# A token mixer on one core: projections in five passes with stacked high and low parts, and a token stage without its loop

**Profile.** How to read it: one execution, slowest core, us unless ns; L and a number is a source line. 1 busy time by engine, 2 the same in 40 slices (tenths; PEclk the granted TensorE clock), 3 DMA queues, 4 the chain that set the end, 5 groups by cost and what they waited for, 6 DMA issues and landing times. The chain is left out here.

```text
span 1744.1 us, 33029 instructions
## 1 busy us (share of the span) xinstructions
PE 1608.9 (92%) x10462; PEld 1501.7 (86%) x10462; DVE 1212.2 (70%) x2597; ACT 998.2 (57%) x2275; POOL 479.1 (27%) x645
## 2 busy tenths in 40 slices
PE   5199999999999999899999999999967777999998
PEld 4199999999999999799999999999967776888886
DVE  2468999897989898887776676777511114888886
ACT  0187787777777777645555555555401113677776
POOL 0012323333323233310000000000000003899987
PEclk9599999999999999899999999999989999999999
DMA  5852444444444433145444444444499997999996
GB/s 162 275 183 103 176 176 175 175 174 175 174 175 169 167 121 131 58 158 166 163 152 155 155 151 159 158 162 153 133 231 257 259 259 219 300 305 306 301 308 213
DMA packets 176635, 331.17 MB, mean 190 GB/s; under 512 B 11225, under 2 KB 81853, under 8 KB 174623
## 3 DMA queue, kind: packets, MB, share of 16 engines
q1 hardware_dynamic: 175775, 328.65, 59.0%
q10 hardware_dynamic: 768, 1.48, 0.4%
HBM read 222.77 MB, written 106.63 MB: 189 GB/s over the span
## 5 line engine op out<-in xcount | busy, mean ns | idle before, releaser
L1267 PE MATMUL psum<-wf_parts,xT_hi 128*128 128x388 f32 x1568 | 328.8, 352 | 0.8 <-ACT xT_hi L749 0.8
L1267 PEld LDWEIGHTS psum<-wf_parts,xT_hi 128*128 128x128 f32 x1568 | 270.2, 191 | 1.2 <-ACT xT_hi L749 1.2
L970 DVE TENSOR_TENSOR xT_lo<-psum,xT_hi 128x1024 fp32r<-128x1024 f32 x196 | 238.0, 1214 | 34.4 <-ACT xT_hi L749 34.2
L1255 PE MATMUL psum<-ident,patch 128*128 128x128 f32 x1568 | 208.3, 277 | 47.0 <-DVE patch L364 47.0
L1294 PE MATMUL psum<-win_hi,xn_hi 96*128 96x384 f32 (+3 forms) x800 | 248.9, 311 | 0.4 <-DVE xn_lo L1082 0.4
L1296 PE MATMUL psum<-win_hi,xn_lo 96*128 96x384 f32 (+3 forms) x800 | 246.0, 307 | 0.0
L1295 PE MATMUL psum<-win_lo,xn_hi 96*128 96x384 f32 (+3 forms) x800 | 244.4, 305 | 0.0
L749 ACT ACTIVATE xT_hi<-psum 128x1024 fp32r<-128x1024 f32 x196 | 201.0, 1025 | 72.9 <-PE psum L1255 72.7
L1255 PEld LDWEIGHTS psum<-ident,patch 128*128 128x128 f32 x1568 | 172.5, 142 | 50.8 <-issue 36.0
L1270 PE MATMUL psum<-wf_parts,xT_lo 128*128 128x194 f32 x1568 | 204.0, 272 | 0.0
L1270 PEld LDWEIGHTS psum<-wf_parts,xT_lo 128*128 128x128 f32 x1568 | 204.0, 192 | 0.0
(11 more groups left out here) (144 smaller groups left out, 3063.7 us busy)
## 6 DMA issues: line engine op xcount, KB each, us to landing
band<-in_x SPq DMA_DIRECT2D x12, 6048.0 KB, 20.6
toep<-padded_filter SPq DMA_DIRECT2D x48, 540.8 KB
gates<-gate SPq DMA_DIRECT2D x50, 448.0 KB, 2.5
gy<-gates SPq DMA_DIRECT2D x50, 448.0 KB, 5.4
hin<-h_tokens SPq DMA_DIRECT2D x50, 390.0 KB, 3.6
hb<-h_tokens SPq DMA_DIRECT2D x50, 390.0 KB, 5.4
x_short<-short SPq DMA_DIRECT2D x50, 384.0 KB, 4.0
x_proj<-proj SPq DMA_DIRECT2D x100, 192.0 KB, 2.1
```

The source lines that it names most:

```text
L970: nc.vector.tensor_tensor(xT_lo[ww % 2][:, :, :].rearrange("p c b -> p (c b)"), ps[:, k:k + 2, :].rearrange("p k b -> p (k b)"), xT_hi[ww ...
L1255: last = nc.tensor.transpose(ps[:, 2 * (ww % 2) + c // 4, 128 * (c % 4):128 * (c % 4) + 128], patch[PATCH_SLOT[ww]][:, 128 * c:128 * c + 1 ...
L1267: nc.tensor.matmul(o, hi[:, c, :], wf_parts[:, c, :], start=(c == 0), stop=False)
```

**Timings so far.**

| | before |
|---|---|
| timed runs, median | 1758.14 us |
| the profiled execution's own time | 1745.97 us |
| its span | 1744.1 us |
| TensorE products, busy | 1608.9 us (92%) |
| VectorE, busy | 1212.2 us (70%) |
| ScalarE, busy | 998.2 us (57%) |
| GpSimd, busy | 479.1 us (27%) |
| token stage, about | 90 to 731 us |
| projection stage, about | 731 to 1262 us |
| convolution stage, about | 1262 to 1400 us |
| mixing stage, about | 1400 to 1744 us |

**Computes.**

```python
h = layernorm(patchify(concat([x] + shifts(x)))) * gamma + beta) @ W + b      # 196 tokens, 192 features
h = concat([cls_tok, h])                                                      # 197 tokens
xn = layernorm(h)
x_short = depthwise_conv3(xn, w_short) + b_short
x_proj, z_proj, v1, v2 = split(xn @ w_in + b_in, 4)                           # w_in: 192 x 768
conv = long_conv(x_proj, sin_basis @ w_filt + b_filt)
h = h + (conv * v1 * v2 * silu(z_proj) + x_short) @ w_out + b_out
h = h + tree(layernorm(h), weights_in, weights_out)                           # 21 nodes, 10 steps
```

**Modification.** In the projection stage the features are split into 128 and 64 instead of 96 and 96. The second part's transpose is doubled (columns 128 to 191 twice), so that its high part stands on partitions 0 to 63 and its low part on 64 to 127 of one tile, `xb_pair`. A third tile, `xb_one`, holds the high part of those 64 features again and two rows of ones. Each product is then a sum of five passes, of 128, 128, 128, 128 and 66 rows. The normalisation goes from VectorE to GpSimd, which also copies the doubled columns; ScalarE writes `xb_one`. The short convolution, its store and its load, and the output projection use parts of 128 and 64, with two transfers where there was one. The weights are loaded and split in the new layout. In the token stage all fourteen bands are written out, on every engine.

```diff
-PART = (HALF, HALF)
+PART = (128, DIM - 128)
+NBIAS = 2
+KTOK = (128, 128, 128, 128, PART[1] + NBIAS)
+KMIX = (128, PART[1] + 1)
...
     def bands(eng, tile):
 
-        for hh in range(3):
-            tile(hh, hh % 2, hh // 2, hh == 0, False)
-        with eng.Fori(0, (GRID - 4) // 2) as j:
-            tile(2 * j + 3, 1, j + 1, False, False)
-            tile(2 * j + 4, 0, j + 2, False, False)
-        tile(GRID - 1, 1, (GRID - 1) // 2, False, True)
+        for hh in range(GRID):
+            tile(hh, hh % 2, hh // 2, hh == 0, hh == GRID - 1)
...
+            def norm(i, s, turn):
+                hold(pool, hin_loaded[s], 16 * (turn + 1))
+                if not (isinstance(i, int) and i < 2):
+                    hold(pool, xnT_in_psum, 2 * (i - 1))
+                for q in range(QUAD):
+                    ins = nc.gpsimd.tensor_scalar(xn[s][:, q, 0:DIM], hin[s][:, q, 0:DIM], hin[s][:, q, DIM:DIM + 1],
+                                                  hin[s][:, q, DIM + 1:DIM + 2], ALU.subtract, ALU.mult)
+                ins.then_inc(xn_normed, 1)
+                hold(pool, xn_normed, i + 1)
+                nc.gpsimd.tensor_copy(xn[s][:, :, DIM:], xn[s][:, :, 128:DIM]).then_inc(xn_ready, 1)
...
             def step2(i, s, turn, on):
                 if on(-1):
+                    norm(i + 1, 1 - s, turn + (1 if s == 1 else 0))
                     hold(pool, xnT_ready, 2 * i + 2)
                     hold(pool, short_ready, 2 * i)
                     nc.gpsimd.tensor_copy(xnT[1 - s][:, :, 0:2, :], xnT[s][:, :, QUAD:QUAD + 2, :]).then_inc(halo_ready, 1)
...
-                        nc.scalar.activation(xn_hi[s][0:HALF, hf, :], xnT[s][:, hf, 2:2 + QUAD, :], ACT.Copy).then_inc(xn_hi_ready, 1)
+                        nc.scalar.activation((xa_hi, xb_pair)[hf][s][:, :], xnT[s][:, hf, 2:2 + QUAD, :], ACT.Copy).then_inc(xn_hi_ready, 1)
+                    nc.scalar.activation(xb_one[s][0:PART[1], :], xnT[s][0:PART[1], 1, 2:2 + QUAD, :], ACT.Copy).then_inc(xb_one_ready, 1)
...
-                    for hf in range(2):
+                    for hf, (p0, out_lo) in enumerate(((0, xa_lo), (PART[1], xb_pair))):
                         dve.wait_ge(xn_hi_ready, 2 * i + hf + 1)
...
-                        nc.vector.tensor_tensor(xn_lo[s][0:HALF, hf, :], xnT[s][:, hf, 2:2 + QUAD, :].rearrange("p l b -> p (l b)"),
-                                                xn_hi[s][0:HALF, hf, :].bitcast(F32), ALU.subtract).then_inc(xn_lo_ready, 1)
+                        nc.vector.tensor_tensor(out_lo[s][p0:128, :], xnT[s][p0:128, hf, 2:2 + QUAD, :].rearrange("p l b -> p (l b)"),
+                                                (xa_hi, xb_pair)[hf][s][p0:128, :].bitcast(F32), ALU.subtract).then_inc(xn_lo_ready, 1)
...
-            def split3(o, lhs, rhs, hf_list=(0, 1)):
-
-                for hf in hf_list:
-                    (ah, al), (bh, bl) = lhs(hf), rhs(hf)
-                    nc.tensor.matmul(o, ah, bh, start=(hf == 0), stop=False)
-                    nc.tensor.matmul(o, ah, bl, start=False, stop=False)
-                    last = nc.tensor.matmul(o, al, bh, start=False, stop=(hf == 1))
+            def stacked(o, lhs, rhs):
+
+                for k in range(len(KTOK)):
+                    last = nc.tensor.matmul(o, lhs(k), rhs(k), start=(k == 0), stop=(k == len(KTOK) - 1))
                 return last
+
+            def weights(c0, c1):
+
+                rows = (wa_hi, wa_lo, wa_hi, wb_hi, wb_lo)
+                return lambda k: rows[k][0:KTOK[k], c0:c1]
...
-                            last = nc.tensor.transpose(ps[0:HALF, hf, 128 * q:128 * q + 128],
-                                                       xn[s][:, q, hf * HALF:(hf + 1) * HALF], ident[:, :])
+                            last = nc.tensor.transpose(ps[:, hf, 128 * q:128 * q + 128], xn[s][:, q, 128 * hf:128 * hf + 128], ident[:, :])
...
+                    rows = (xa_hi[p], xa_hi[p], xa_lo[p], xb_pair[p], xb_one[p])
+
+                    def tok(q0, q1):
+                        return lambda k: rows[k][0:KTOK[k], 128 * q0:128 * q1]
...
                         for q in range(2):
-                            last = split3(ps[:, 2 + 3 * pr_ + q, 0:2 * DIM], tok(2 * pr_ + q),
-                                          lambda hf: (win_hi[0:K[hf], hf, DIM:3 * DIM], win_lo[0:K[hf], hf, DIM:3 * DIM]))
+                            last = stacked(ps[:, 2 + 3 * pr_ + q, 0:2 * DIM], tok(2 * pr_ + q, 2 * pr_ + q + 1), weights(DIM, 3 * DIM))
...
             def load_sh(i):
                 s = i % SHS
-                sp.dma_start(sh[s][0:HALF, :, :], short_scr[:, :, QUAD * i + 1:QUAD * i + 1 + QUAD, :].rearrange("p h l b -> p h (l b)"))\
+                sp.dma_start(sh[s][:, 0, :], short_scr[0:128, QUAD * i + 1:QUAD * i + 1 + QUAD, :].rearrange("p l b -> p (l b)"))\
+                    .then_inc(sh_loaded[s], 16)
+                sp.dma_start(sh[s][0:PART[1], 1, :], short_scr[128:DIM, QUAD * i + 1:QUAD * i + 1 + QUAD, :].rearrange("p l b -> p (l b)"))\
                     .then_inc(sh_loaded[s], 16)
```

More of the change, by code:

```diff
@@ L118, in build @@
     zeros = fixed.take("zeros", [128, ROWF])
-    w_out_sb = fixed.take("w_out_sb", [HALF + 1, 2, DIMN])
+    w_out_sb = fixed.take("w_out_sb", [128, 2, DIMN])
     node_out = fixed.take("node_out", [128, QUAD, DIM])
     node_inT = fixed.take("node_inT", [HALF, 2, NODEX])
-    taps = fixed.take("taps", [HALF, 2, 3])
-    taps_b = fixed.take("taps_b", [HALF, 2])
+    node_inP = fixed.take("node_inP", [128, 2, NODEX])
+    taps = fixed.take("taps", [128, 2, 3])
+    taps_b = fixed.take("taps_b", [128, 2])
     half_neg = fixed.take("half_neg", [128, 16])
@@ L169, in build @@
     filt_p = pr2.take("filt_pad", [HALF, 2, GPADW])
-    nodes = pr2.take("nodes", [NODEX, DIM])
+    nodes = pr2.take("nodes", [NODEX, DIM + PART[1]])
     node_m = pr2.take("node_mean", [NODEX, 1])
@@ L176, in build @@
     r2 = Region(big)
-    win = r2.take("win", [HALF + 1, 2, 3 * DIM + DIMN])
-    win_hi = r2.take("win_hi", [HALF + 1, 2, 3 * DIM + DIMN], F32R)
-    win_lo = r2.take("win_lo", [HALF + 1, 2, 3 * DIM + DIMN], F32R)
-    hin = [r2.take(f"hin{s}", [128, QUAD, HCOL]) for s in range(2)]
[L181 to L184, removed]
+    NWIN = 3 * DIM + DIMN
+    once = Region(big)
+    win = once.take("win", [128, 2, NWIN])
+    win_b = once.take("win_b", [PART[1] + NBIAS, NWIN])
+    win_bh = once.take("win_bh", [PART[1] + NBIAS, NWIN], F32R)
+    xnT = [r2.take(f"xnT{s}", [128, 2, QUAD + 2, 128]) for s in range(2)]
+    xa_hi = [r2.take(f"xa_hi{s}", [128, QUAD * 128], F32R) for s in range(2)]
+    assert once.at <= r2.at
+    wa_hi = r2.take("wa_hi", [128, NWIN], F32R)
+    wa_lo = r2.take("wa_lo", [128, NWIN], F32R)
+    wb_hi = r2.take("wb_hi", [128, NWIN], F32R)
+    wb_lo = r2.take("wb_lo", [PART[1] + NBIAS, NWIN], F32R)
+    hin = [r2.take(f"hin{s}", [128, QUAD, HCOL]) for s in range(2)]
+    xn = [r2.take(f"xn{s}", [128, QUAD, DIM + PART[1]]) for s in range(2)]
+    assert r2.at <= big + 4 * BAND * PITCH
+    xa_lo = [r2.take(f"xa_lo{s}", [128, QUAD * 128], F32R) for s in range(2)]
+    xb_pair = [r2.take(f"xb_pair{s}", [128, QUAD * 128], F32R) for s in range(2)]
+    xb_one = [r2.take(f"xb_one{s}", [PART[1] + NBIAS, QUAD * 128], F32R) for s in range(2)]
     silu = [r2.take(f"silu{p}", [128, 2, DIM]) for p in range(2)]
@@ L187, in build @@
     gate = [r2.take(f"gate{s}", [128, QUAD, DIMN]) for s in range(2)]
-    short = [r2.take(f"short{s}", [HALF, 2, QUAD * 128]) for s in range(2)]
+    short = [r2.take(f"short{s}", [128, 2, QUAD * 128]) for s in range(2)]
     proj = [r2.take(f"proj{s}", [HALF, 2, QUAD, 128]) for s in range(2)]
@@ L211, in take_sh @@
     def take_sh(s):
-        sh[s] = r4.take(f"sh{s}", [HALF + 1, 2, QUAD * 128])
+        sh[s] = r4.take(f"sh{s}", [128, 2, QUAD * 128])
     def take_hb(s):
@@ L249, in build @@
     LATE_STEPS = 3
-    BIAS_STEP = 15
+    BIAS_STEP = 20
     carried = S("carried")
@@ L437, in _ @@
                 .then_inc(pads_stored, 16)
[L438 to L444, removed]
+            sp.dma_start(short_scr[0:HALF, PTOK, :], zeros[0:HALF, 0:128]).then_inc(pads_stored, 16)
+            sp.dma_start(short_scr[HALF:DIM, PTOK, :], zeros[0:HALF, 0:128]).then_inc(pads_stored, 16)
+            sp.dma_start(w_out_sb[PART[1]:PART[1] + 1, 1, 0:DIM], rep(b_out, 1)).then_inc(small_loaded, 16)
+            for hf, (d0, n) in enumerate(((0, PART[0]), (PART[0], PART[1]))):
+                sp.dma_start(w_out_sb[0:n, hf, 0:DIM], w_out[d0:d0 + n, :]).then_inc(small_loaded, 16)
+                sp.dma_start(taps[0:n, hf, :], w_short[d0:d0 + n].rearrange("p o k -> p (o k)")).then_inc(small_loaded, 16)
+                sp.dma_start(taps_b[0:n, hf:hf + 1], b_short[d0:d0 + n].rearrange("(p o) -> p o", o=1),
+                             allow_slow_non_contiguous=True).then_inc(small_loaded, 16)
             for q in range(QUAD):
@@ L463, in _ @@
             load_band(1, 1, 0, BAND)
[L464 to L471, removed]
```

(80 more changed lines are left out.)

62 lines of the change are left out of this document (31 added, 31 removed).

**Forecast.** TensorE was taken to bound the projection stage, busy for 529.6 of 531 us. The sum was 1758 - 81 - 17 + 3 = 1663 us, 8 times in 10 between 1642 and 1695.

**Outcome.** New time over old: 0.9463, so faster.

The changed kernel takes 1661.67 us, the median of four runs (1656.38 to 1673.97); the kernel before took 1755.24 us beside it, also the median of four (1745.99 to 1760.91). The ratio is 0.9463, with a 95% interval from 0.9426 to 0.9500. The forecast was 1663 us. Of all executions in this document one counts as slow, the profiled one of the kernel with the loop put back (1677.22 us, where the fastest of that kernel took 1651.31 us), and the ratios leave it out.

A forecast was written before the change was run, and what follows sets the result against it.

The forecast's parts named there:

- 81 for the passes: Projection stage: five passes instead of six per product take five sixths of 9.72 us, 1.62 us less per batch, 81 us over fifty.
- 17 for stops at the end of the token stage's loop: Token stage: five stops of TensorE at turns of two bands, 3 to 4 us each, give 15 to 20 us.
- 3 at the seam between the two stages: Between token and projection stage: more weight copies and the first normalisation on GpSimd add perhaps 3 us.
- the other engines stay below the new batch: Projection stage: VectorE, ScalarE and GpSimd keep below about 8.9 us a batch; GpSimd's added work is 1.2 to 3 us.
- The forecast's strongest way to a slower kernel: Projection stage: GpSimd's normalisation and halo copy set a batch of about 12 us, kernel about 1816 us; slower given 0.03.

**Why the forecast was right, and where its reasons were not.**

**The main cause.** The projection stage of this kernel is set by TensorE alone, and each of its products, a sum of matrix passes, lost one of six passes of unchanged width in columns. A batch of four tokens went from 10.52 to 8.92 us, and the stage from 533.8 to 455.7 us, 78.1 of the 93.6 us by which the median fell. With a sixth pass of 128 rows put back, and all else as changed, a batch took 10.58 us, the stage 534.9 us and the kernel 1749.66 us.

**The sum, and what in it was luck.** The forecast was a fall of 95 us: 81 for the passes and 17 for stops at the end of the token stage's loop, less 3 at the seam between the two stages. Measured were 93.6 us on the medians, and in the profiles 78.1, 17.0 and 4.3 us. The first term was understood. The second came out right although it stood on a wrong cause and a wrong count, and that is luck.

**The forecast took one sixth of the products' 9.72 us a batch, 81 us in all.** That was right in mechanism and within 3 us in size. It rested on TensorE being busy for 529.6 of 531 us of the stage before, and on the price of a pass staying the same while its width in columns does. It stayed the same: from the start of one pass to that of the next it is 0.175 us for 384 columns, 0.11 us for 224 and 0.23 us for 512 in both kernels. The rows make no difference either: four passes now have 128 rows where they had 96 or 97, the fifth has 66, and the spacings are equal. A batch has four products of 384 columns, four of 224 and two of 512; one pass less in each is 1.6 us, as measured. The durations of single passes (0.27 to 0.40 us) would have misled, since they overlap: by them one pass less in each product would be 3.3 us.

**It held that the other engines stay below the new batch.** Right, but one estimate was off. The normalisation and its copy on GpSimd were put at 1.2 to 3 us a batch, from a plain copy of 616 ns for 512 columns. Measured were 4 x 1197 + 424 ns = 5.2 us: the subtract-and-multiply with two per-partition scalars took 1197 ns in the mean for 192 columns, 3.2 times VectorE's 374 ns, so the rate of a plain copy was the wrong measure for it. With the halo copy (two tokens carried over to the next batch) that is 5.9 of 8.92 us, still off the path. The forecast's strongest way to a slower kernel, GpSimd's chain setting a batch of about 12 us, would have needed about 2.7 us for each of the four instructions. With the normalisation left on VectorE, which is then busy for 90% of the stage, the batch was again 8.92 us and the kernel took 1665.14 us. So the move to GpSimd brought nothing measurable.

**It gave 17 us to the loop's five stops.** The forecast read, from a stop of 2.67 us at the end of a turn and slower work behind it, that each of five ends of a turn costs 3 to 4 us. The size was right, 17.0 us, but the count and the cause were not. The loop of five turns has four jumps back, and only those cost much: VectorE stood still for 2.8 to 2.9 us at each, TensorE for 2.6 to 2.7 us behind it. The clock adds to that. These are the stretches around one stop in the kernel before (span, busy us by engine, granted clock):

```profile
303.00:308.00 5.00, 3.11 (x24) 2.94 (x22) 2.02 (x6) 2.50 (x5) 2.51 (x2) 1.00 0.00 2
308.00:313.00 5.00, 4.23 (x19) 4.23 (x20) 4.06 (x11) 1.85 (x3) 1.77 (x3) 0.66 0.70 242
313.00:318.00 5.00, 5.00 (x42) 5.00 (x41) 3.71 (x7) 2.70 (x6) 3.12 (x2) 1.00 0.91 329
```

After an idle of 2.67 us the granted clock averages 0.66 of full over the next 5 us, between its levels of 1.2 and 2.4 GHz, and eight products of 388 columns take 2.93 us there against 1.67 us elsewhere. Over the ten us from each of the other three stops it averages 0.66, 0.83 and 1.00, so at one stop it didn't fall at all. A step of the token stage (eight transposes and their products) takes 3.17 us. The starts around this stop give its price:

```profile
302.79 1.03 PE L1255 MATMUL psum<-ident,patch 128*128 128x128 f32 x8
308.77 1.42 PE L1255 MATMUL psum<-ident,patch 128*128 128x128 f32 x8 [2.67 <-DVE patch L364]
313.57 1.04 PE L1255 MATMUL psum<-ident,patch 128*128 128x128 f32 x8
316.74 1.04 PE L1255 MATMUL psum<-ident,patch 128*128 128x128 f32 x8
```

One step took 5.98 us and the next 4.80 us, 4.4 us more than two steps elsewhere, and the four stops cost 4.4, 5.7, 4.4 and 3.7 us, 18.1 us in all. The stages differ by 17.0 us and not by 18.1 mainly because the changed kernel's profile lost 1.9 us at its start, where the clock averaged 0.56 over 79 to 91 us against 0.79 before.

The cause was put down to the loop as such, and this step failed. With the loop put back into the changed kernel the token stage took 628.9 us against 627.6 without it, and the kernel 1663.21 us against 1661.67. With the loop kept in the kernel before, and only five small instructions added on VectorE ahead of it, the token stage fell from 644.6 to 630.6 us and the kernel's ratio to before was 0.9923 (0.9893 to 0.9953). In time that can't be told from what writing out all bands alone gave, 0.9917 (0.9891 to 0.9942). On one of the two DMA queues that fetch instructions, the kernel before had 21 fetches between 300 and 690 us, one of them 0.9 us into each stop of VectorE; with the five instructions added there was one in all. So the stop hangs on where VectorE's loop stands in its own stream: as it stood, a jump back had to wait for code, and moved by five instructions, it didn't. The change itself adds five instructions on VectorE ahead of the token stage. The run with the loop put back shows that the changed kernel needs no straight code to be rid of the stops; that those five are what moved it is likely and was only shown on the kernel before. The loop isn't quite free even so. With the bands written out the token stage took 625.7 us in three profiles (on the kernel before, with the sixth pass, and with the normalisation on VectorE), against 628.9 and 630.6 us with the loop and no stops; the kernel after took 627.6 us with its slow start. In the second of these 1.8 us are a lower clock at the start of the stage; about 3 us are the loop's, some 0.6 us a turn.

The Trainium skill, "Runtime: NRT & Kernel Launch", section "Instruction fetch mechanics", says that a taken branch whose target isn't in the current window of two pages forces a fetch before execution can go on. The trace agrees, with 2.9 us at a jump back and fetches inside the loop, though it doesn't show the window. The same section says that kernels prefer full unrolling where possible; here a shift of the loop gave all but about 3 us of what unrolling gave.

**It put 3 us on the seam** between the token stage and the projection stage. Measured were 4.3 us: from the last token product to the first transposes it went from 7.0 to 11.3 us. The four normalising instructions on GpSimd now stand ahead of the meeting of the engines, where VectorE did them in 1.24 us. With them back on VectorE the seam was 8.4 us, so 2.9 of the 4.3 us are theirs; the rest was not taken apart. This timeline of the kernel after shows it (start, us, engine and line, idle before with releaser):

```profile
714.62 4.67 POOL L685 TENSOR_SCALAR xn<-hin 128x192 f32<-128x192 f32 x4
719.35 0.40 POOL L689 COPY xn<-xn 128x256 f32<-128x256 f32 x1
...
719.89 1.94 PE L1336 MATMUL psum<-ident,xn 128*128 128x128 f32 x8 [11.01 <-POOLq L333]
```

**The forecast said nothing of the convolution stage,** which was 189.4 us in the profile before and 209.8 us after. The changed projections aren't needed for it: with only the token stage written out, and the old projections, it was 213.3 us. With the unchanged kernel profiled again it was 193.6, and with five instructions added on VectorE 198.2 us. In the profiles before and after TensorE waits there for the load of `src`, 40.4 and 59.8 us, the DMA engines are full for all but 2% of the stage, and the bytes are the same, 48.3 MB; what differs is the rate at which they arrive. Stretches of the kernel before (first) and of the kernel with only the token stage written out (second), whose last two columns are DMA share and GB/s:

```profile
1300.00:1400.00 100.00, 79.15 (x432) 71.02 (x430) 12.72 (x13) 11.10 (x14) 0.00 (x0) 1.00 1.01 258
```

```profile
1300.00:1400.00 100.00, 70.05 (x374) 62.62 (x373) 11.32 (x12) 9.93 (x12) 0.00 (x0) 0.98 1.00 227
```

258 GB/s and 227 GB/s at the same full share. What sets the rate stays open. Chance from execution to execution is one reading, and the timed medians speak for it: they differ by 93.6 us, as the stages without this one do (92.4 us), so a lasting loss of 20 us is ruled out. The profiles alone don't show it: the two of one and the same kernel differ by only 4 us, and the five kernels with new projections or written-out bands all lie at 206.8 to 213.3 us, above the three at 189.4 to 198.2 us with neither. The interval of the ratio leaves room for a lasting loss of some us.

**What to carry to other kernels.**

Where TensorE is busy all through a stage, price a change by the starts of like products one step apart, width by width. The number of passes times the price of their width set the time, and here passes of 66 to 128 rows had one price, so stacking short parts into full height pays in proportion to the passes saved. The price isn't proportional to the columns at small widths: the spacing was 0.11 us for 128, for 194 and for 224 columns, and 0.175 us for 384. Before unrolling a loop to be rid of a stop at its end, look whether the stop is a wait for code ("issue" idle of the engine, with an instruction fetch that starts inside it), and shift the loop by a few instructions first. Fetches alone are no sign: the written-out bands had 37 in 390 us and no stop. Don't take the difference of two single profiles for the effect of a change: here one stage of full DMA differed by 20 us between them, and the medians showed nothing of it.

**What the runs showed that was not expected.**

- Five useless VectorE instructions ahead of a loop made the kernel 14 us faster (1742.14 against 1756.57 us), by taking away four stops of VectorE of 2.8 to 2.9 us, each of which had cost 3.7 to 5.7 us on TensorE.
- A subtract-and-multiply with two per-partition scalars on 128 x 192 took 1197 ns in the mean on GpSimd (about 1.0 us for three of a batch's four, 1.5 to 2.0 us for the first) and 374 ns on VectorE, while GpSimd copied 128 x 512 in 681 ns.
- The same transfers, at the full share of the DMA engines, moved 227 to 258 GB/s in single executions of different kernels, and 258 and 251 GB/s in two of the same kernel.
